# Cross-attention with a routed feed-forward: attention scores at full array width in eight groups, weighted sums in two pairs

**Profile.** One profiled execution on the slowest core, in us unless ns is written; L12 is line 12 of the kernel. 1 busy time (PEld: TensorE's weight loads), 2 busy tenths in 40 slices (PEclk: granted clock), 3 DMA queues, 4 the chain that ended last, 5 costly groups with the idle time before them and its releaser, 6 DMA issues. The chain is left out here.

```text
span 1006.8 us, 20531 instructions
## 1 busy us (share of the span) xinstructions
PE 876.4 (87%) x6067; PEld 697.9 (69%) x6067; DVE 754.0 (75%) x1660; ACT 508.0 (50%) x921; POOL 595.7 (59%) x564
## 2 busy tenths in 40 slices
PE   3899999999999999999751117999999999999994
PEld 2657767776776777676441115989888899999984
DVE  3568878878887887788478975798877777777642
ACT  1345565565556555655426404555555556555541
POOL 4136666567556655766643256378887776775344
PEclk9779999999999999999775558999999999999997
DMA  4255566556555655665342015256666666555433
GB/s 139 98 166 185 185 198 214 191 185 207 201 186 195 214 202 176 205 219 183 113 160 83 0 37 165 94 165 171 162 172 190 162 159 156 155 156 147 110 68 42
DMA packets 129518, 156.55 MB, mean 155 GB/s; under 512 B 22452, under 2 KB 104628, under 8 KB 129352
## 3 DMA queue, kind: packets, MB, share of 16 engines
q1 hardware_dynamic: 104072, 113.08, 34.4%
q0 software_dynamic: 15616, 25.70, 12.1%
q10 hardware_dynamic: 9792, 17.31, 4.7%
HBM read 74.93 MB, written 26.28 MB: 101 GB/s over the span
## 5 line engine op out<-in xcount | busy, mean ns | idle before, releaser
L345 POOL TENSOR_SCALAR XN<-X,mv,rstd 128x256 f32<-128x256 f32 x126 | 152.9, 1221 | 129.9 <-DMA xn_table<-XN 65.9
L578 DVE TENSOR_REDUCE NM<-bank 128x4 f32<-128x480 f32 x256 | 159.8, 656 | 83.5 <-PE bank L733 83.5
L411 ACT ACTIVATE PT<-bank 120x512 f32<-120x512 f32 x256 | 138.9, 596 | 126.4 <-PE bank L758 122.7
L1630 PE MATMUL bank<-W2H,HH 128*128 128x256 f32 x512 | 144.8, 283 | 2.0 <-issue 2.0
L1632 PE MATMUL bank<-W2H,HL 128*128 128x256 f32 x512 | 143.7, 281 | 0.0
L1631 PE MATMUL bank<-W2L,HH 128*128 128x256 f32 x512 | 143.6, 280 | 0.0
L1097 POOL DMA_INDIRECT out_dram<-C,IO x60 | 111.3, 1855 | 50.6 <-issue 30.9
L1359 DVE TENSOR_TENSOR HL<-hf,HH 128x512 fp32r<-128x512 f32 x128 | 87.3, 691 | 49.2 <-ACT HH L1514 48.6
L534 DVE RECIPROCAL RR<-RC 128x256 f32<-128x256 f32 x64 | 111.0, 1736 | 9.6 <-POOL OT L355 9.3
L733 PEld LDWEIGHTS bank<-KX,QX 128*128 128x128 f32 x512 | 73.6, 197 | 55.2 <-DVE NM L578 28.8
L733 PE MATMUL bank<-KX,QX 128*128 128x240 f32 x512 | 105.1, 319 | 4.6 <-DMA QX<-QL 3.0
(11 more groups left out here) (189 smaller groups left out, 1783.1 us busy)
## 6 DMA issues: line engine op xcount, KB each, us to landing
QX<-QH ACTq DMA_DIRECT2D x64, 256.0 KB
W<-w1T_dram SPq DMA_DIRECT2D x16, 1024.0 KB, 5.8
W<-w2T_dram SPq DMA_DIRECT2D x16, 1024.0 KB, 5.8
X<-x_dram SPq DMA_DIRECT2D x32, 256.0 KB, 2.9
QX<-QL SPq DMA_DIRECT2D x32, 256.0 KB
XB<-x_dram SPq DMA_DIRECT2D x32, 256.0 KB, 3.0
RC<-PVS SPq DMA_DIRECT2D x64, 128.0 KB, 2.1
OC<-PVS SPq DMA_DIRECT2D x64, 128.0 KB, 2.8
```

Of the source, the lines that this page charges most:

```text
L345: ins = pool.tensor_scalar(dst[:, t, :], src[:, t, :], mv[:, t, 0:1], rstd[:, t:t + 1], ALU.subtract, ALU.mult)
L411: act.activation(PT[u][0:M, HE * k:HE * (k + 1), :], score_bank(b, k // 2)[k % 2][0:M, :], ACT.Exp, scale=SCALE) \
L578: dve.tensor_reduce(NM[u][:, t, :].rearrange("p (f n e) -> p n e f", n=HN, e=HE)[:, n, :, :], smax_bank[q % 2][:, 0:4 * M].rearrange("p (e ...
L1630: pe.matmul(o, wh, xh, start=first, stop=False)
```

**Timings so far.**

| what | value |
| --- | --- |
| time, median of 3 runs (lowest to highest) | 1006.29 us (1004.48 to 1012.93) |
| the profiled execution's own time, its span | 1008.56 us, 1006.8 us |
| mean granted TensorE clock | 0.927 |
| TensorE matmul busy | 876.4 us, 87% |
| VectorE busy | 754.0 us, 75% |
| ScalarE busy | 508.0 us, 50% |
| GpSimd busy | 595.7 us, 59% |

**Computes.**

```python
# x (32, 256, 256), ctx_1024 (32, 120, 256), 16 heads of 16, float32
def _L0_xattn_ref(x, y, Wq, Wk, Wv, Wp, bp):
    q = _split_heads(x @ Wq)
    k = _split_heads(y @ Wk)
    v = _split_heads(y @ Wv)
    attn = jnp.einsum('bhid,bhjd->bhij', q, k) * SCALE
    attn = jax.nn.softmax(attn, axis=-1)
    out = jnp.einsum('bhij,bhjd->bhid', attn, v)
    b, h, n, d = out.shape
    out = out.transpose(0, 2, 1, 3).reshape(b, n, h * d)
    return out @ Wp + bp
...
x = x + _L0_xattn_ref(_layernorm(x, axis=-1), ctx_1024, ...)
x = x + _L0_ffn_ref(_layernorm(x, axis=-1), ...)  # router logits, top 512 tokens for each of 16 experts, two-layer GELU
```

**Change tried.** The scores of a batch are made by `scores(k)` in eight groups of two matmuls that use all 128 rows of KX and QX, each with its own count of `score_done`, in place of four groups of four matmuls that used 64 rows each. The ones that meet the maxima in QX are now only in the rows of a block's own half. The weighted sums stand in two pairs. The cycle begins at another point of the list, and offsets and orders on all engines are changed with it. The parts left out change offsets and counts alike.

```diff
+NX = HN * HALVES
...
-    ones = sb("ones", [HALVES, H * M], FP32)
+    ones = sb("ones", [1, H * M // HALVES], FP32)
...
         for u in range(2):
-            sp.dma_start(KX[u][MAX_ROW:P:HP, :, :, :, :].bitcast(FP32).rearrange("p n f e m -> p (n f e m)"), ones[:, :]) \
-                .then_inc(ones_moved, 16)
+            for f in range(HALVES):
+                row = HP * f + MAX_ROW
+                sp.dma_start(KX[u][row:row + 1, :, f, :, :].bitcast(FP32).rearrange("p n e m -> p n (e m)"),
+                             ones[:, :].rearrange("p (n r) -> p n r", n=HN)).then_inc(ones_moved, 16)
...
-                    hold(score_done, HN * (b - 1))
+                    hold(score_done, NX * (b - 1))
-                b, u, j, live = batch(i, c, -2)
+                b, u, j, live = batch(i, c, -1)
-                    hold(score_done, HN * (b - 1))
+                    hold(score_done, NX * (b - 1))
...
                                  X1[u][:, :, :]).then_inc(x1_stored[u], 16)
             def store_xn2():
-                b, u, j, live = batch(i, c, 4)
+                b, u, j, live = batch(i, c, 2)
                 if live:
                     hold(xn2_ready, b + 1)
                     sp.dma_start(xn_table.rearrange("(p t) d -> p t d", t=NT)[:, bass.ds(TB * b, TB), :],
                                  XN2[u][:, :, :]).then_inc(xn2_stored[u], 16)
+            low_queries()
+            row_sums(1)
+            attended()
+            store_x1()
+            residual()
             context()
+            store_xn2()
             rows()
-            residual()
             row_sums(0)
+            clear_maxima()
             keys(2, KL, kl_ready)
             keys(0, KH, kh_ready)
-            row_sums(1)
-            store_xn2()
             keys(1, KH, kh_ready)
-            store_x1()
-            clear_maxima()
-            low_queries()
-            attended()
-        run(sp, step, -3, 4)
+        run(sp, step, -4, 2)
...
             rows1()
+            deviations2(2)
+            rows2()
             attended()
-            if last == 1:
-                deviations2(2)
             residual()
-            rows2()
             if last == -1:
                 search_constants(pool, search_const, *search_consts)
-            if last != 0:
-                deviations2(1)
...
                 if live:
-                    act.wait_ge(score_done, HN * b + k // 2 + 1)
+                    act.wait_ge(score_done, NX * b + k + 1)
                     wait(act, pv_done, HN * (b - 2) + k // 2 + 1)
                     act.activation(PT[u][0:M, HE * k:HE * (k + 1), :], score_bank(b, k // 2)[k % 2][0:M, :], ACT.Exp, scale=SCALE) \
                         .then_inc(exp_ready, 1)
             def keep_pv(half, ready):
-                b, u, j, live = batch(i, c, 0)
+                b, u, j, live = batch(i, c, half)
...
                     ins.then_inc(xn2T_ready, 1)
+            keep_pv(1, pvs1_ready)
+            maxima()
+            move_high()
+            keys()
             exp(0)
             exp(1)
             values()
-            keys()
             exp(2)
             exp(3)
-            rows2()
             exp(4)
             exp(5)
+            rows2()
+            rows()
             keep_pv(0, pvs0_ready)
             exp(6)
             exp(7)
-            rows()
             if known(i) and 2 * i + c == B + 2:
                 act.wait_ge(lt_done, 1)
                 act.activation(LT[:, 0:P * 4], logits_t[0][:, :], ACT.Copy).then_inc(lt_ready, 1)
                 act.activation(LT[:, P * 4:P * EARLY], logits_t[1][:, 0:P * (EARLY - 4)], ACT.Copy).then_inc(lt_ready, 1)
-            keep_pv(1, pvs1_ready)
             queries()
-            maxima()
-            move_high()
...
             last = 2 * i + c - (B - 1) if known(i) else -B
-            if last == 2:
-                keep_logits()
-                last_rows()
-            for q in range(4):
-                row_max(q)
+            row_sums(0)
+            residual()
             if last == 4:
                 odd_logits()
-            if last != 2:
-                keep_logits()
+            keep_logits()
+            if last == 2:
+                last_rows()
...
                 dve.tensor_copy(LT[:, P * EARLY:CT], logits_t[1][:, P * (EARLY - 4):P * 4]).then_inc(lt_ready, 1)
-            for q in range(4, NQ):
+            row_sums(1)
+            low_keys()
+            for q in range(6):
                 row_max(q)
             rows()
-            row_sums(0)
+            for q in range(6, NQ):
+                row_max(q)
             low_queries()
-            if last != 0:
-                residual()
-            row_sums(1)
-            if last == 0:
-                residual()
-            low_keys()
...
                     ins.then_inc(q_done, 1)
             def values():
-                b, u, j, live = batch(i, c, -2)
+                b, u, j, live = batch(i, c, -1)
...
                         ins = pe.transpose(max_bank[0:H, t * P:(t + 1) * P], NM[u][:, t, :], ident[:, :])
                     ins.then_inc(nmT_done, 1)
-            def scores(n, off):
-                b, u, j, live = batch(i, c, off)
-                if live:
-                    if n == 0:
+            def scores(k):
+                b, u, j, live = batch(i, c, 0)
+                if live:
+                    n, f = k // HALVES, k % HALVES
+                    if k == 0:
                         pe.wait_ge(max_moved[u], 16 * (j + 1))
-                    wait(pe, exp_ready, H // HE * b + 2 * (n - (n > 0 and known(b) and b == B - 1)))
+                    wait(pe, exp_ready, NX * b + (k - HALVES * (2 if n > 0 and known(b) and b == B - 1 else 1) + 1))
                     for e in range(HE):
-                        for f in range(HALVES):
-                            own = slice(HP * f, HP * (f + 1))
-                            ins = pe.matmul(score_bank(b, n)[f][0:M, e * S:(e + 1) * S], KX[u][own, n, f, e, :],
-                                            QX[u][own, HE * n + e, :], start=True, stop=True)
+                        ins = pe.matmul(score_bank(b, n)[f][0:M, e * S:(e + 1) * S], KX[u][:, n, f, e, :],
+                                        QX[u][:, HE * n + e, :], start=True, stop=True)
                     ins.then_inc(score_done, 1)
-            def weigh(k, off):
-                b, u, j, live = batch(i, c, off)
+            def weigh(k):
+                b, u, j, live = batch(i, c, 0)
...
                     pe.matmul(bank[3][:, 0:HALVES * M], QX[0][:, 0, 0:P], KX[0][:, 0, :, 0, :], start=True, stop=True)
             def router_logits():
-                b, u, j, live = batch(i, c, 3)
+                b, u, j, live = batch(i, c, 4)
...
             last = 2 * i + c - (B - 1) if known(i) else -B
+            maxima()
+            if last == 2:
+                keep_clock(CLOCK)
+            project()
+            keys()
+            router_logits()
+            scores(0)
+            scores(1)
+            values()
+            scores(2)
+            scores(3)
+            max_scores(0)
+            scores(4)
+            max_scores(1)
+            scores(5)
             rows2()
+            rows()
             if last == 3:
                 turn_logits(1, 0, EARLY)
-            max_scores(0)
-            scores(2, 0)
-            max_scores(1)
-            weigh(1, 0)
             max_scores(2)
+            weigh(0)
+            weigh(1)
             max_scores(3)
-            scores(3, 0)
-            weigh(2, 0)
+            scores(6)
             max_scores(4)
+            scores(7)
             max_scores(5)
-            rows()
-            weigh(3, 0)
+            queries()
             max_scores(6)
             max_scores(7)
-            queries()
-            maxima()
-            if last == 1:
-                keep_clock(CLOCK)
-            project()
-            router_logits()
-            keys()
-            scores(0, -1)
-            values()
-            scores(1, -1)
-            weigh(0, -1)
-        run(pe, step, -3, 3)
+            weigh(2)
+            weigh(3)
+        run(pe, step, -2, 4)
...
```

More of the change, by code:

```diff
@@ L224, in attended @@
             def attended():
-                b, u, j, live = batch(i, c, 0)
+                b, u, j, live = batch(i, c, 1)
                 if live:
@@ L232, in row_sums @@
             def row_sums(g):
-                b, u, j, live = batch(i, c, 0)
+                b, u, j, live = batch(i, c, g)
                 if live:
@@ L266, in rows @@
             def rows():
-                b, u, j, live = batch(i, c, -3)
+                b, u, j, live = batch(i, c, -4)
                 if live and not (known(b) and b < 2):
@@ L429, in maxima @@
             def maxima():
-                b, u, j, live = batch(i, c, -1)
+                b, u, j, live = batch(i, c, 0)
                 if live:
                     act.wait_ge(nmT_done, b + 1)
-                    before = batch(i, c, 0)
```

(11 more changed lines are left out.)

**Effect.** Slower: a run takes 1.2% more time than it did.

The changed kernel takes 1018.89 us (median of 10 runs, 1011.59 to 1020.18), the kernel before 1005.72 us (10 runs beside it, 1002.42 to 1012.93): a ratio of 1.0115, with a 95% interval of 1.0085 to 1.0145. The forecast was 994 us, with a range of 974 to 1014.

A forecast was written before the change was run, and what follows sets the result against it. The prediction took the order and joints of TensorE's own stream to bound the attention stage. Saving 0.68 us and adding about 0.3 us of waits nets 0.38 us a batch, times 32 is 12 us: 994 us, range 974 to 1014.

The forecast's parts named there:

- 0.105 us each: Score matmuls in the attention stage: four half-row ones follow one another in 0.42 us, so full-width ones should cost no more.
- The joints: TensorE's switches between narrow and full-array work: about 0.17 us per narrow run, four fewer, saving 0.68 us a batch.
- The new waits: TensorE in the attention stage: 0.2 us a batch added waiting for VectorE's row maxima, perhaps 0.1 for single exponentials.
- The sum for a batch: Attention stage: joints saved less waits added give a net gain of 0.38 us a batch, times 32 is 12 us.
- a new numbering: Attention pipeline: "one cycle later" mostly renumbers cycles and its depth hardly changes; no time was given for it.
- The rival for a slower kernel: Late VectorE maxima delay low queries and QX transfers: 0.8 us more wait a batch, 1020 us; slower by over 1% had 0.17.

**Why the prediction was wrong.**

The prediction said 994 us, faster by 1.2%; the kernel became slower by 1.15% (0.85 to 1.45), from 1005.72 to 1018.89 us.

**The main cause.** Before the change the score matmuls on 64 rows ran in twos, one on each half of the array's rows. The prediction had read four of them in 0.42 us as 0.105 us each, one after another, and so priced the full-width ones at nothing more. That step failed. It took a group of narrow matmuls together with its joint (the time that a switch between narrow and full-array work costs) as if it were work alone, while for the maximum scores beside it the joint had been taken out. With every score matmul made twice, four more half-row ones cost 0.24 us and four more full-width ones 0.47 us, so 0.060 against 0.118 us each. That a half-row one is not simply faster shows with half rows in the new order, where a group has two matmuls of one half: it took 0.42 us, as long as four of both halves. For 16 score matmuls a batch that is 16 x 0.058 = 0.93 us a batch where the sum had 0. The trace of the kernel before could have told it: in a group that begins at 205.64 us two matmuls have started by 205.66, and the other two only between 205.84 and 205.90.

The Trainium skill, TensorE: Matmul & The Clock Gate, section "Why this matters for your kernels", says that small matmuls in distinct row groups run at the same time and that a single one on 32 rows takes as long as one on 128. These traces agree for 64 rows: with half rows in the new order, two matmuls of one half took 0.43 us to the next group and two maximum-score matmuls on all 128 rows, with narrow neighbours as well, 0.42 us; four of both halves took 0.42 to 0.43 us.

**The joints.** The prediction had 0.17 us for each run of narrow work and four runs fewer, 0.68 us a batch. This step was right in kind and somewhat small: two maximum-score matmuls fell from 0.42 us among narrow neighbours to 0.22 among full-width ones, and two groups of weighted sums from 2 x 0.57 to 1.00 us. It counted a group of scores and the weighted sums right behind it as one run. But in the kernel before, such a group took 0.43 us (L758 scores, L779 weighted sums):

```profile
205.64 0.50 PE L758 MATMUL bank<-QX,KX 64*120 64x256 f32 x4
206.07 0.64 PE L779 MATMUL bank<-PT,VA 120*32 120x256 f32 x8
```

One between full-width neighbours took 0.42 us, so each of the eight narrow groups paid its own joint. With two pairs left, six joints went and not four; at 0.18 us for each of the four groups of scores and 0.14 for two groups of sums that would be 1.00 us by estimate. By difference (a batch grew 0.33 us; 0.93 of width and 0.30 of waits were added) the joints gave back about 0.90 us; that number is an estimate too and was not isolated. The Trainium skill, TensorEngine Tiling (Array Packing), section "Key Properties", says that a change of tiling mode drains TensorE; the 0.20 us that two maximum-score matmuls lose when their neighbours become full-width are in agreement with it.

**The new waits.** The prediction estimated 0.2 us a batch for VectorE's row maxima and 0.1 us for single exponentials. Idle time of TensorE rose from 0.28 to 0.58 us a batch, so the total of 0.3 came true, but not its parts: over 20 batches in the middle, the idle time before the maximum scores and their transposes rose from 0.04 to 0.46 us a batch, and that before the scores fell from 0.22 to 0.11. The match of the total is partly luck. Waits inside a run of matmuls do not show as idle time either: four full-width scores took 0.82 us where four others took 0.55, while the four matmuls of the values took 0.69 us up to the next scores after the change (200.31 to 201.00) and 1.35 us before it, 0.22 of them idle (L719 values):

```profile
200.11 1.12 PE L719 MATMUL bank<-wv_sb,CTX 128*120 128x256 f32 x4
201.46 0.49 PE L758 MATMUL bank<-QX,KX 64*120 64x256 f32 x4 [0.22 <-ACT PT L411]
```

What these hidden waits changed is in the 0.90 us put down to the joints.

**The sum for a batch.** Predicted -0.68 + 0.30 = -0.38 us; measured +0.33 us, 14.58 to 14.91, which 0.93 of width, 0.30 of idle time and the remainder of -0.90 make up. The sign turned on the missing term: with 0.93 us added, the prediction's own sum is +0.55 us.

**Width and order are not independent.** Full width alone, in the old order, made a batch 0.20 us longer and the kernel 1.0068 (1.0042 to 1.0093) of before, 5.9 us. The new order with half rows made a batch 0.93 us longer and the kernel 1.0349 (1.0288 to 1.041): its groups of two matmuls use one half only, so nothing is left to run beside, and every group pays its joint. In that order full width wins back 0.6 us a batch. So the full width makes up for most of what the eight groups broke (0.6 of 0.93 us), and the two together still lose to four half-row groups. With full width as given, the new order adds 0.13 us a batch in the middle of the stage.

**The end of the stage.** The prediction took the shift of the residual for a new numbering and gave the end no term. In the middle of the stage that is so, but at the end GpSimd normalises the batch before ahead of the last attended product, and VectorE takes the last reciprocal behind a residual. From the last transposes of maxima to the last logits the stage took 34.8 us instead of 31.2. With the old order put back in that one cycle it took 31.2, and the kernel 1013.08 us, about 4 us less by the ratios (1.0075 for 1.0115, with intervals of 1.0047 to 1.0102 and 1.0085 to 1.0145 that overlap). This is a second omitted term, 3.6 us of a loss of 13.2.

**The account.** Over some 27 full batches (the prediction took all 32) 0.33 us make 8.9 us, of which 0.20 x 27 = 5.4 belong to width and 0.13 x 27 = 3.5 to the order with full width in place; the end adds 3.6. Together 12.5 us against 13.2 by the medians. The sum leaves out the first batches: in the profiled executions the first two distances between the transposes of maxima were 17.7 and 17.4 us before, 15.2 and 13.9 after, and what sets them stays open.

**The rival for a slower kernel** was that low queries and their transfers come late and hold up the maximum scores. Among the changed kernel's waits in the middle of the stage there is none of TensorE for these transfers. The 1020 us that the prediction gave this rival came near the measured 1018.89 by luck, for another reason.

**What to carry to other kernels.**

Before replacing matmuls on part of the rows by full-width ones with zeros, find whether the narrow ones run side by side: look at when the second one starts, or put more of them into a group and take the slope, since a group's time divided by its count mixes the work and the joint. If narrow groups are kept, each should have work for all parts of the array; two matmuls of one half cost as much as four of both. And when the order of a pipeline is turned, work out the last cycle by itself, as what has slack in the middle lies on the only path there.

**What the runs showed of the hardware.**

- Two half-row matmuls of 256 columns on different halves run at the same time, also if the instructions come as two of one half and then two of the other: 0.43 us a group against 0.42 to 0.43 in alternation, and 1006.02 us for the kernel against 1006.33.
- Each group of half-row matmuls costs about 0.18 us besides its work: a group of four is 0.42 us where the slope from four to eight gives 0.24 for four. The work of two matmuls of one half costs no less than that of four of both, 0.42 us a group.
- Groups of weighted sums, matmuls on 32 columns of the array, have a joint as well: eight take 0.57 us, sixteen 1.00, so 0.43 for eight and 0.14 for the joint.
